# Row maxima of both token halves in one transposition with 128-column weights

## The diff under test

The three bf16 parts of the maxima now lie in a tile `mcols` of 128 columns a branch, 96 of them used (two halves of 3 x 16) and the rest zero. One transposition with all 128 columns as the weights takes the place of two with 48 columns. The result has both halves of the tokens on different partitions (96 x 128 in place of 48 x 256), so that ScalarE copies a tile of another shape, and two transfers a branch, each with rows of 128 tokens, take the place of one with rows of 256. The waits for the transfers count 32 in place of 16.

```diff
+    MROWS = 2 * 3 * NH
...
-        mparts = sb("mparts", [P, 2, 2, 3, NH], bf16)
-        mT = sb("mT", [48, 2, WIN], bf16)
+        mcols = sb("mcols", [P, 2, P], bf16)
+        mparts = mcols[:, :, 0:MROWS].rearrange("p b (q r h) -> p b q r h", q=2, h=NH)
+        mT = sb("mT", [MROWS, 2, P], bf16)
...
-                sp.dma_start(stack[NPART:KROWS, par, b, 0, :, :, :].rearrange("r h t n -> r (h t) n"), mT[:, b, :]
-                             ).then_inc(m_in[b], 16)
+                for q in range(2):
+                    sp.dma_start(stack[NPART:KROWS, par, b, 0, :, :, q * P:(q + 1) * P].rearrange("r h t n -> r (h t) n"),
+                                 mT[q * MROWS // 2:(q + 1) * MROWS // 2, b, :]).then_inc(m_in[b], 16)
...
-                    act.wait_ge(m_in[b], nth(back(a), 16, 15))
-                act.activation(mT[:, b, :], TR[0:48, 0:WIN // 2].bitcast(bf16), ACT.Copy).then_inc(mT_ready[b], 1)
+                    act.wait_ge(m_in[b], nth(back(a), 32, 31))
+                act.activation(mT[:, b, :], TR[0:MROWS, 0:P // 2].bitcast(bf16), ACT.Copy).then_inc(mT_ready[b], 1)
...
+            dve.memset(mcols[:, :, :], 0.0)
...
-                    pe.wait_ge(m_in[0], nth(c, 16, 15))
+                    pe.wait_ge(m_in[0], nth(c, 32, 31))
                 if u == LU:
-                    pe.wait_ge(m_in[1], nth(c, 16, 15))
+                    pe.wait_ge(m_in[1], nth(c, 32, 31))
...
-                trb = TR[:, :].bitcast(bf16)
-                for q in range(2):
-                    last = pe.transpose(trb[0:48, q * P:(q + 1) * P], mparts[:, b, q, :, :].rearrange("p r h -> p (r h)"), identb[:, :])
-                last.then_inc(mT_full[b], 1)
+                pe.transpose(TR[:, 0:P // 2].bitcast(bf16), mcols[:, b, :], identb[:, :]).then_inc(mT_full[b], 1)
```

## The computation

```python
x = x + _layernorm(attn(_layernorm(x), ...))       # attn: see below
x = x + _layernorm(ffn(_layernorm(x), ...))        # 32 experts, top-1, capacity 1.25
...
def _mha(x, W_in, b_in, W_out, b_out, mask):       # called per window
    ...
    scores = jnp.einsum('bhqd,bhkd->bhqk', q, k) * scale + mask
    a = jax.nn.softmax(scores, axis=-1)
    o = jnp.einsum('bhqk,bhkd->bhqd', a, v)
    ...
local_out = _sliding_window_attn(x @ proj_local, ..., 128)
global_out = _sliding_window_attn(x @ proj_global, ..., 256)
fused = w[0] * local_out + w[1] * global_out       # w = softmax(fusion_w), then a layernorm
```

## The kernel as it stood

| what | value |
|---|---|
| time, median of 3 (lowest to highest) | 1499.58 us (1499.39 to 1502.19) |
| span of the profiled execution | 1496.0 us |
| TensorE matmul busy | 1433.1 us (96%) |
| VectorE busy | 1214.9 us (81%) |
| ScalarE busy | 874.9 us (58%) |
| GpSimd busy | 722.8 us (48%) |
| TensorE's waits, 100 to 1150 us | 9.1 us in all: 4.3 us for ScalarE's `pt`, 2.7 us once for issue, 2.1 us for `xn` |
| the DMA queue's (SyncE's) longest wait in sum | 214.7 us, 60 times, for ScalarE's `mT` |

### Profiler output for the unedited kernel

One profiled execution on the slowest core, in us unless ns is written; L12 is line 12 of the kernel. 1 busy time (PEld: TensorE's weight loads), 2 busy tenths in 40 slices (PEclk: granted clock), 3 DMA queues, 4 the chain that ended last, 5 costly groups with the idle time before them and its releaser, 6 DMA issues. The chain is left out here.

```text
span 1496.0 us, 38366 instructions
## 1 busy us (share of the span) xinstructions
PE 1433.1 (96%) x13021; PEld 1047.0 (70%) x13021; DVE 1214.9 (81%) x3509; ACT 874.9 (58%) x1907; POOL 722.8 (48%) x1133
## 2 busy tenths in 40 slices
PE   7889999999999999999999999999999888999995
PEld 4566777777777777777777777777777555777773
DVE  6677888888888888888888888888888773888886
ACT  3356776776767776677777766777776632222220
POOL 4113444544454445444555445555554331566665
PEclk9999999999999999999999999999999999999998
DMA  7998666666766666666666666667777313454641
GB/s 144 172 232 196 116 114 109 112 115 113 115 113 112 116 118 113 115 115 117 113 111 115 114 113 112 114 114 117 113 109 108 105 31 125 152 162 161 194 126 38
DMA packets 253411, 183.32 MB, mean 123 GB/s; under 512 B 29446, under 2 KB 251849, under 8 KB 253216
## 3 DMA queue, kind: packets, MB, share of 16 engines
q1 hardware_dynamic: 232976, 165.14, 57.7%
q10 hardware_dynamic: 13328, 12.00, 2.9%
q0 software_dynamic: 6912, 3.73, 1.3%
HBM read 55.78 MB, written 38.04 MB: 63 GB/s over the span
## 5 line engine op out<-in xcount | busy, mean ns | idle before, releaser
L1026 DVE TENSOR_REDUCE mx<-bank 128x2 f32<-128x512 f32 (+1 forms) x768 | 509.4, 671 | 125.2 <-PE bank L1508 102.6
L764 ACT ACTIVATE pt<-bank 128x512 f32<-128x512 f32 x768 | 436.4, 596 | 147.5 <-PE bank L1435 130.7
L1471 PE MATMUL bank<-xnT,weff 128*128 128x256 f32 x1024 | 247.6, 385 | 1.3 <-ACT xnT L856 0.8
L551 POOL TENSOR_TENSOR parts<-rest,parts 128x512 bf16<-128x512 f32 x128 | 149.4, 1167 | 194.5 <-ACT parts L781 194.5
L1471 PEld LDWEIGHTS bank<-xnT,weff 128*128 128x128 f32 x1024 | 187.5, 191 | 26.2 <-ACT xnT L856 1.0
L1511 PE MATMUL bank<-stack 96*128 96x256 bf16 x1024 | 197.2, 274 | 7.2 <-DVE mx L1026 7.0
L1433 PE MATMUL bank<-stack 128*128 128x256 bf16 x1024 | 196.1, 272 | 1.8 <-ACT pt L764 1.8
L1511 PEld LDWEIGHTS bank<-stack 96*128 96x128 bf16 x1024 | 85.3, 97 | 94.2 <-issue 47.8
L775 ACT ACTIVATE parts<-bank,bqk 128x256 bf16<-128x256 f32 x256 | 106.4, 467 | 67.0 <-PE bank L1471 64.8
L1662 PE MATMUL bank<-eT,ew 128*128 128x320 f32 x512 | 143.3, 433 | 0.8 <-ACT eT L898 0.8
L1435 PE MATMUL bank<-tri,identb 128*128 128x226 bf16 x512 | 133.5, 261 | 0.0
(11 more groups left out here) (169 smaller groups left out, 2692.9 us busy)
## 6 DMA issues: line engine op xcount, KB each, us to landing
stack<-parts SPq DMA_DIRECT2D x384, 128.0 KB, 4.6
stack<-parts SPq DMA_DIRECT2D x768, 64.0 KB, 2.6
slots_scratch<-zeros ACTq DMA_DIRECT2D x16, 650.0 KB, 5.6
xr<-x SPq DMA_DIRECT2D x32, 256.0 KB
out<-obuf SPq DMA_DIRECT2D x32, 256.0 KB, 3.2
ew<-w_gate SPq DMA_DIRECT2D x32, 256.0 KB, 3.9
ew<-w_up SPq DMA_DIRECT2D x32, 256.0 KB, 4.8
ew<-w_down SPq DMA_DIRECT2D x32, 256.0 KB, 4.2
```

The source lines that it names most:

```text
L551: pool.tensor_tensor(parts[:, j, 2, :], rest[:, j % 2, :], parts[:, j, 1, :], ALU.subtract).then_inc(lo_ready, 1)
L764: act.activation(pt[:, u % PTR, :], S2[u % 2][:, :], ACT.Exp).then_inc(p_ready, 1)
L1026: dve.reduce_max(dst, src, AX.X).then_inc(s1_read, 1)
L1471: last = pe.matmul(bank[:, t * WIN:(t + 1) * WIN], weff[:, b, c, qk * D + t * P:qk * D + (t + 1) * P], xnT[:, par, c, :], start=(c == 0), ...
```

## On the chip

Slower: a run takes 1.5% more time than it did.

The kernel became slower: 1521.06 us (1517.69 to 1524.40, 4 runs) against 1499.49 us for the kernel before on the same chip, a ratio of 1.015 with a 95% interval of 1.0131 to 1.017. The profiled execution has a span of 1520.5 us, 24.5 us more than before.

What follows compares the result with a forecast made beforehand. TensorE, busy 96% of the span, was taken to bound the kernel; 0.25 us saved at each of 64 uses gives 16 us, of which 13 us were expected, so 1486.5 us, range 1480 to 1496 us.

Steps and rivals of the forecast that it cites:

- The saving on TensorE: At each transposition of the maxima, one full-width load replacing two narrow ones saves about 0.25 us, 16 us in 64 uses.
- the slack of the chain behind: Behind the transposition, a second transfer issue of at most 0.77 us was taken to fit before the global scores.
- SyncE's 214.7 us of waiting for the copies: In SyncE's line, 214.7 us of waiting for the copies was counted as slack for the second issue.
- the 4 us of room ahead of the first global scores: The issue before ended 4.9 us ahead of the scores' first matmul, leaving some 4 us for the landing.
- The strongest way to be slower: At 32 global branches TensorE waits some 0.5 us for late short-row transfers, about 1510 us; slower by over 0.2%: chance 0.06.

## Looking back

### Why the prediction was wrong

**The main cause is the second transfer.** Put into the kernel before by itself, with the old transpositions, it took the time from 1497.2 to 1513.7 us. At equal tile addresses the wide transposition took 1488.5 us with one transfer a branch and 1508.2 us with two, 19.7 us apart; beside it only the place of the halves in the 128 columns and ScalarE's copy differ (two instructions with one transfer, one with two). The second transfer adds 0.73 us of issue to SyncE's line, the order in which SyncE issues its transfers, ahead of the local keys and the residual rows. That this issue costs more than the shorter pieces do is likely and not fully shown: with the second transfer issued by ScalarE the 96 pieces stayed, the residual rows landed 11.4 us after ScalarE's copy instead of 12.3 us, and TensorE's wait for the normalised rows fell from 14.1 to 0.6 us; but that kernel's steps were also longer by a new wait for ScalarE, and it took 1504.2 us.

**The saving on TensorE was right for a use and too large in the sum.** The forecast was 0.25 us a use, from two narrow transpositions to one whose weights load as the score matmuls' do, 16 us in 64 uses, of which 13 us were expected. Measured were 0.26 us at either transposition of a step (from 0.48 to 0.22 us between the neighbours of a global one), but steps shorter by 0.36 us and not by 0.52 us, and 1488.5 us against 1497.6 us, 9.2 us less, with one transfer and the old addresses. In that run part of the rest is a wait for ScalarE, which copies in two instructions there: the weight loader's idle time ahead of the global scores, until ScalarE's exponentials, rose from 5.9 to 9.2 us. The Trainium skill (TensorE: Matmul & The Clock Gate, section on weight-path perf modes) states that the fast weight load is on with 128 weights in a type other than fp32. The trace agrees in kind: the load of 128 columns took 97 ns in the median, and one of 48 columns 101 ns. More of the saving lies in the weight loader's wait, which is read from the trace alone: its idle time ahead of these loads fell from 13.2 us in 64 cases to 0.3 us in 2.

**The step that failed is the slack of the chain behind.** The prediction took SyncE's 214.7 us of waiting for the copies, and the 4 us of room ahead of the first global scores, to mean that a second issue costs nothing. That waiting lies ahead of the maxima, and nothing that stands behind them in the line can use it. The room was read for the maxima's own consumer. The tight consumers are others: the six transfers of the local keys and the load of the residual rows come next in the line, and their users are the row scores at the next step's start and a transposition 6.7 us into it, which in nearly all steps had some 0.65 us or less to spare. A late load of the residual rows is a loop: the addition, the normalisation and its transposition come later, then the next local maxima, then the next load. Each step takes as long as this loop once it is longer than TensorE's work; TensorE waited for the transposition's rows in 23 of 25 steps, which were 37.04 us long in the mean, and undisturbed ones 35.74 us. In the mean of these steps the residual rows were issued 6.41 us after ScalarE's copy of the maxima and the addition began 6.50 us later; before it was 5.22 and 6.21 us. Of the 1.19 us at the issue 0.78 us is the second transfer, and 0.36 us the keys' own issues, which took longer; why was not shown. A shorter step on TensorE also leaves the loop less room. Moving the load of the residual rows ahead of the maxima only passed the wait on to the local keys (30.9 us of it, 1515.0 us).

**The strongest way to be slower named the wrong wait.** It had TensorE waiting for the maxima's transfers at every global branch. After the change TensorE waited 20.7 us for the normalised rows and 11.4 us for the local keys between 100 and 1150 us; the maxima themselves are hardly among the waits.

**A part was not in the prediction at all: the new tiles move all later ones.** An unused tile of 128 bytes in the kernel before cost 0.38% (1503.3 us), with the same instructions and transfers: 1024-byte packets took 103.6 instead of 97.5 ns, in a kernel whose DMA engines are 99% busy in a part of each step. The change puts the stack 384 bytes lower, which is 512 bytes away from the place that the unused tile gives it, and the packets took 104.1 ns; with every other tile kept at its old address the whole change cost 0.71% and not 1.5%. The Trainium skill (DMA: Bandwidth & Descriptors, section on how a descriptor splits into AXI transactions) says that a descriptor that does not start on a 256-byte boundary costs further beats, and tells this of what is read. A shift by 128 bytes changes where a piece starts against such a boundary, but the stack's pieces are the written side, and no run here shows that rule at work: why these packets are slower was not shown.

What stays open: the parts do not add up. The transposition alone gives 0.62%, the split alone costs 1.03%, the shift alone 0.38%, which makes 0.8%; the whole is 1.5%. The shift cost more with the other changes in place: 0.38% alone, 0.7% under the wide transposition with one transfer (1499.2 against 1488.5 us), 0.8% with the second transfer as well. That slack which is used up once is not there for the next delay fits this, but was not tried by itself.

### What to carry to other kernels

A DMA queue's waiting time counts as slack only for what is issued before that wait ends; an issue added behind it delays everything later in the line, so look up the users of the next transfers and how much they have to spare, not just the user of the one that is added. When a tile changes its size, keep the later tiles where they were (a spacer does it) until it is known what the shift does by itself. And an issue moved to another engine is paid there: 0.73 us on ScalarE came back as a wait of 0.58 us for its exponentials.

### What the runs showed of the hardware

- A transfer of 12 KB in 48 pieces of 256 bytes took 754 ns to issue, one of 24 KB in 48 pieces of 512 bytes 774 ns, one of 16 such pieces 554 ns and one of 32 such pieces 677 ns. A key transfer of 128 pieces of 1024 bytes took 592 ns. So the issue did not follow the bytes, and between kinds of transfer not the number of pieces either. The Trainium skill (DMA: Bandwidth & Descriptors, "Issuing engines are not separate DMA queues") says that another issuing engine saves only the sequencer's time, "which is usually small relative to the DMA itself". Here a second issue of some 0.7 us a branch came with about 1% of the kernel's time (1513.7 against 1497.2 us).
- A shift of the tiles by 128 bytes raised the queue's work from 863 to 906 us per engine for the same 232976 packets; under the wide transposition with one transfer the same shift raised it from 863 to 900 us.
